# A DLRM tower on one core: upper layers in units of 64 samples with samples on the partitions, and the next piece's rows weighed before the interactions

### What is the reference?

```python
x = layer_norm(dense_t @ Wd.T, gd, bd)                      # 512 x 128
y = layer_norm(einsum('bnd,ed->bne', sparse_t, Ws), gs, bs) # 26 rows -> 128
y = layer_norm(einsum('bne,pn->bep', y, Wsi), gsi, bsi)     # 26 -> 32
T = concatenate([x[:, None, :], swapaxes(y, 1, 2)], axis=1) # 33 x 128
Z = einsum('bnd,bmd->bnm', T, T)
Zflat = Z[:, TRIL_I, TRIL_J]                                # 528
z = layer_norm(Zflat @ Wl.T, gl, bl) * mask                 # 512, first 384 used
h = concatenate([z, r_dense_t], axis=1)                     # 384 + 256
h = maximum(h @ W_top1 + b_top1, 0.0)                       # 512
h = maximum(h @ W_top2 + b_top2, 0.0)                       # 256
y = h @ W_top3                                              # 1
```

### What does the change do?

The upper layers now run for a unit of 64 samples. A unit's samples are the stationary operand, and the weights are the moving one, 256 (or 128) columns at a time: one half of the outputs lands on partitions 0 to 63, the other on 64 to 127. The result has samples on the partitions and has to be turned before the next layer (`linear_turned`, `first_turned`). The sum of squares comes from ScalarE's accumulator, with a one-column matmul that adds the two halves. The division by the deviation is moved behind the first layer and joined with the addition of the dense part; the last layer's products and sums are one VectorE instruction, and one matmul at the end gathers all answers. `weigh(i + 1)` now stands before `interact(i - 1)` in pass i, and the row variance and its root follow it on the other engines. Units start at passes 3, 5, 7 and so on.

```diff
+US = 64
+NUNIT = B // US
...
+        def started(i):
+            return (i - 3) // 2 if i >= 3 and i % 2 == 1 else None
+        def halfway(i):
+            return (i - 4) // 2 if i >= 4 and i % 2 == 0 else None
+        def ended(i):
+            return (i - 5) // 2 if i >= 5 and i % 2 == 1 else None
...
+            def linear(j, chunks):
+                for c in chunks:
...
+                    z = zr[:, j % 2, c, :] if c < QC else z9[:, samples(j)]
+                    w = wg[:, c, :] if c < QC else w9c[:]
+                    for h in range(2):
+                        got = mm(far(j)[US * h:US * (h + 1), :], z, w[:, HO * h:HO * (h + 1)], start=c == 0, stop=c == QC,
+                                 skip_group_check=True)
...
+            def linear_turned(j):
+                pe.wait_ge(l_sb, j + 1)
+                if j < LAST:
+                    pe.wait_ge(l_sq, j + 1)
+                for n in range(2):
+                    got = nc.tensor.transpose(near(j)[:, P * n:P * (n + 1)], yl[:, j % 2, P * n:P * (n + 1)], ident)
+                got.then_inc(lT_done, 1)
...
+                mm(halves(j), view["pair"], yss[:, j:j + 1], start=True, stop=True).then_inc(q_done, 1)
...
+            def first_layer(j):
+                pe.wait_ge(lT_sb, j + 1)
...
+                for c in range(NU):
+                    for h in range(2):
+                        got = mm(far(j)[US * h:US * (h + 1), :], ylT[:, j % 2, turned_chunk(c)], w1_sb[:, c, HO * h:HO * (h + 1)],
+                                 start=c == 0, stop=c == NU - 1, skip_group_check=True)
                 got.then_inc(h1_done, 1)
...
+            def second_layer(j):
...
+                for h in range(2):
+                    mm(second(j)[US * h:US * (h + 1), :], ident[:, US * h:US * (h + 1)], view["b2"], start=True, stop=False,
+                       skip_group_check=True)
+                for c in range(H1 // P):
+                    for h in range(2):
+                        got = mm(second(j)[US * h:US * (h + 1), :], h1T[:, j % 2, turned_chunk(c)], w2_sb[:, c, H2O * h:H2O * (h + 1)],
+                                 start=False, stop=c == H1 // P - 1, skip_group_check=True)
                 got.then_inc(h2_done, 1)
...
+            weigh(0)
             for i in range(NPIECE):
-                weigh(i)
+                new, half, old = started(i), halfway(i), ended(i)
                 if i >= 1:
                     if i == 1:
                         pe.wait_ge(wsg_ready, 1)
...
+                if old is not None:
+                    first_turned(old)
+                if new is not None:
+                    relay(new)
+                if half is not None:
+                    linear(half, (3, 4))
                 if i == 0:
                     pe.wait_ge(wexp_ready, 1)
                 mix(i)
...
+                if half is not None:
+                    linear_turned(half)
+                    squares_summed(half)
+                if old is not None and i < NPIECE - 1:
+                    second_layer(old)
+                if i == NPIECE - 1:
+                    biased_last()
+                    embed(i)
+                else:
+                    weigh(i + 1)
                 if i >= 1:
                     if i == 1:
                         pe.wait_ge(xsum_sb, 1)
                     interact(i - 1)
+                if i == NPIECE - 1:
+                    second_layer(old)
+                if new is not None:
+                    linear(new, (0, 1, 2))
+                if half is not None:
+                    first_layer(half)
+            linear(LAST - 1, (3, 4))
+            interact(NPIECE - 1)
+            linear_turned(LAST - 1)
+            squares_summed(LAST - 1)
+            relay(LAST)
             first_layer(LAST - 1)
...
+            linear(LAST, range(QC + 1))
+            first_turned(LAST - 1)
+            linear_turned(LAST)
+            squares_summed(LAST)
             second_layer(LAST - 1)
...
             first_layer(LAST)
+            first_turned(LAST)
             second_layer(LAST)
-            answer(LAST)
+            answers()
...
+            def linear_squares(j):
+                act.wait_ge(l_done, j + 1)
...
+                a.activation(ysq[:], far(j), ACT.Square, accum_out=yss[:, j:j + 1]).then_inc(l_sq, 1)
...
+                v.scalar_tensor_tensor(h1[:, j % 2, :], far(j), yrs[:, j:j + 1], hd[:, j, :], ALU.mult,
+                                       ALU.add).then_inc(h1_sb, 1)
...
+                v.scalar_tensor_tensor(h2[:], second(j), 0.0, view["w3"], ALU.max, ALU.mult,
+                                       accum_out=acc[:, j:j + 1]).then_inc(h2_sum, 1)
```

More of the change, by code:

```diff
@@ L19 @@
 NPIECE = B // PS
-PPB = P // PS
+RING = 8
+PPU = US // PS
 NG = PS // 4
-BG = P // 4
+UG = US // 4
 NU, ND = USED // P, DENSE // P
@@ L53, in piece_chunks, with turned_chunk @@
     return range(0, 7) if i % 2 == 0 else range(7, TW)
+def turned_chunk(c):
+    n = P * (c % 2) + US * (c // 2)
+    return slice(n, n + US)
 def partner(p, j):
@@ L89, in build @@
         w2_sb = sb("w2_sb", [P, H1 // P, H2])
+        tops_sb = sb("tops_sb", [P, sum(w for _, w in TOPS)])
         view = {}
-        for tile, parts in ((const, CONSTS), (cols, COLS)):
+        for tile, parts in ((const, CONSTS), (cols, COLS), (tops_sb, TOPS)):
             n = 0
@@ L111, in build @@
         bias = sb("bias", [P, SB * PJ])
+        sumr = sb("sumr", [P, PJ])
         gg = sb("gg", [P, QC])
@@ L181, in build, with near, far, second @@
         m_done, m_sb, n_done, n_sb, hd_done, hd_sb = map(sem, ["m_done", "m_sb", "n_done", "n_sb", "hd_done", "hd_sb"])
[L182 to L185, removed]
+        l_done, l_sq, l_sb, lT_done, lT_sb, q_done, l_std, l_inv = map(
+            sem, ["l_done", "l_sq", "l_sb", "lT_done", "lT_sb", "q_done", "l_std", "l_inv"])
+        h1_done, h1_sb, h1T_done, h1T_sb, h2_done, h2_sum, o_done, o_sb, out_done = map(
+            sem, ["h1_done", "h1_sb", "h1T_done", "h1T_sb", "h2_done", "h2_sum", "o_done", "o_sb", "out_done"])
         setup = sem("setup")
         block = ctx.enter_context(nc.Block())
[L193 to L198, removed]
+        LAST = NUNIT - 1
+        def started(i):
[4 more added lines that the diff above has]
+            return (i - 5) // 2 if i >= 5 and i % 2 == 1 else None
+        def near(j):
+            return pM[:, 0:HO] if j < LAST else pR[:, 0:HO]
+        def far(j):
+            return pM[:, HO:] if j < LAST else pU[:, HO:]
+        def second(j):
+            return pR[:, 0:H2O] if j == LAST - 2 else near(j)[:, 0:H2O]
+        def halves(j):
+            return pU[:, 0:1] if j < LAST - 1 else pY[:, 512 * (j - LAST + 1):512 * (j - LAST + 1) + 1]
+        def aside(n):
+            return pM if n < 2 else pR
         def embedded(i):
@@ L217, in bank_parts, with samples @@
                 yield c, a - lo, a - SB * m, z - a + 1
-        def samples(k):
-            return slice(P * k, P * (k + 1))
+        def samples(j):
+            return slice(US * j, US * (j + 1))
         @block.sync
@@ L256, in turn @@
                     pe.wait_ge(r_sb, i)
+                if i == 2:
+                    pe.wait_ge(b1_ready, 1)
+                if 4 <= i <= 5:
+                    pe.wait_ge(hd_sb, i - 1)
                 cs = piece_chunks(i)
@@ L281, in mix @@
                     pe.wait_ge(u_sb, i)
+                if halfway(i - 1) is not None:
+                    pe.wait_ge(l_std, halfway(i - 1) + 1)
                 both = [list(bank_parts(2 * (i % 2) + h)) for h in range(2)]
@@ L305, in biased_last @@
                 for h in range(2):
-                    mm(pV[:, 512 * h:512 * (h + 1)], ident, bias[:], start=True, stop=False, skip_group_check=True)
+                    mm(pV[:, 512 * h:512 * (h + 1)], view["bsr"][D * h:D * h + 1, :],
+                       sumr[D * h:D * h + 1, :].unsqueeze(1).to_broadcast([1, SB, PJ]), start=True, stop=False,
+                       skip_group_check=True)
             def interact(i):
@@ L311, in interact @@
                     pe.wait_ge(z_fold, i)
[L312 to L315, removed]
+                if started(i + 1) is not None:
+                    pe.wait_ge(n_sb, started(i + 1) + 1)
+                if i % PPU == 0:
+                    pe.wait_ge(xcol_sb, i // PPU + 1)
                 for g in range(NG):
@@ L323, in interact, with relay @@
                 got.then_inc(z_done, 1)
[L325 to L331, removed]
+            def relay(j):
+                pe.wait_ge(z_fold, PPU * (j + 1))
+                if j == 0:
+                    pe.wait_ge(hd_sb, 2)
+                if j == LAST:
+                    pe.wait_ge(h2_sum, LAST - 1)
+                for s in range(4):
+                    for q in range(4):
+                        got = mm(near(j)[PJ * q:PJ * (q + 1), US * s:US * (s + 1)], ident[:, PJ * s:PJ * (s + 1)],
+                                 zf[:, j % 2, SC + QC * q:SC + QC * (q + 1), :], start=True, stop=True)
```

(247 more changed lines are left out.)

182 lines of the change are left out of this document (79 added, 103 removed).

### What does the profiler show before the change?

One profiled execution on the slowest core, in us unless ns is written; L12 is line 12 of the kernel. 1 busy time (PEld: TensorE's weight loads), 2 busy tenths in 40 slices (PEclk: granted clock), 3 DMA queues, 4 the chain that ended last, 5 costly groups with the idle time before them and its releaser, 6 DMA issues.

```text
span 180.7 us, 5333 instructions
## 1 busy us (share of the span) xinstructions
PE 153.9 (85%) x2285; PEld 117.0 (65%) x2285; DVE 114.1 (63%) x246; ACT 82.9 (46%) x191; POOL 100.9 (56%) x108
## 2 busy tenths in 40 slices
PE   0798879798998989979998997999899798789264
PEld 0365333586896858868775885787497655779263
DVE  3885955986747465669686757878684876820410
ACT  3021267556376665373756636355662734220211
POOL 2778777777777777777777777777770000000000
PEclk9999987985599999999999999999999999999999
DMA  5944911111111111111111111111110000000000
GB/s 137 312 140 115 323 46 29 22 33 22 34 24 32 29 26 29 25 29 33 25 29 29 29 26 27 28 30 29 27 32 11 0 0 4 0 4 4 0 0 0
DMA packets 5945, 8.02 MB, mean 44 GB/s; under 512 B 2177, under 2 KB 3329, under 8 KB 5794
## 3 DMA queue, kind: packets, MB, share of 16 engines
q0 software_dynamic: 3328, 3.41, 9.8%
q1 hardware_dynamic: 2594, 4.27, 7.3%
HBM read 7.67 MB, written 0.00 MB: 42 GB/s over the span
## 4 chain that ended last, share of the span: by engine, by line
PE 38%; DVE 26%; ACT 17%; issue 7%; POOL 7%; DMA 3%; ACTq 0%
DVE tvar L750 7%; POOL rows L244 7%; ACT t L558 6%; DVE T L758 6%; PE pV L272 5%; PE pM L394 4%; DVE rvar L736 3%; PE pU L287 3%; PE pZ L321 3%; PE pM L352 3%; PE pY L298 3%; DVE prod L729 3%; DMA rows<-in_tables,idx 2%; PE pU L352 2%; PE pR L262 2%
## 5 line engine op out<-in xcount | busy, mean ns | idle before, releaser
L244 POOL DMA_INDIRECT rows<-in_tables,idx x104 | 100.7, 968 | 34.3 <-issue 31.4
L729 DVE TENSOR_TENSOR prod<-pV,rows 128x192 f32<-128x192 f32 (+1 forms) x32 | 10.5, 369 | 25.0 <-PE pV L272 24.9
L750 DVE TENSOR_REDUCE tvar<-t 128x32 f32<-128x1024 f32 x16 | 19.5, 1220 | 3.4 <-ACT t L558 2.4
L287 PE MATMUL pU<-wexp,rows 128*64 128x192 f32 (+4 forms) x256 | 20.2, 300 | 0.0
L298 PE MATMUL pY<-uT,wsg 64*128 64x512 f32 x60 | 18.9, 679 | 1.4 <-ACT pY L551 1.4
L551 ACT COPY pY<-bias 128x512 f32<-128x512 f32 x30 | 17.0, 601 | 6.5 <-DVE bias L870 6.0
L287 PEld LDWEIGHTS pU<-wexp,rows 128*64 128x64 f32 x256 | 17.0, 137 | 4.5 <-DVE rows L743 1.8
L758 DVE TENSOR_TENSOR T<-pY,trs 128x512 f32<-128x512 f32 x30 | 19.3, 686 | 0.5
L272 PE MATMUL pV<-gram,rowsT 64*128 64x64 f32 x208 | 16.5, 288 | 1.2 <-ACT rowsT L534 1.1
L539 ACT ACTIVATE rsd<-rvar,eps 128x7 f32<-128x7 f32 (+1 forms) x16 | 4.8, 299 | 25.8 <-DVE rvar L736 25.8
L272 PEld LDWEIGHTS pV<-gram,rowsT 64*128 64x128 f32 x208 | 14.3, 195 | 2.6 <-issue 1.2
(11 more groups left out here) (134 smaller groups left out, 222.8 us busy)
## 6 DMA issues: line engine op xcount, KB each, us to landing
rows<-in_tables,idx POOLq DMA_INDIRECT x104, 2.5
w_sb<-in_w SPq DMA_DIRECT2D x5, 256.0 KB, 3.9
wl_sb<-in_wl SPq DMA_DIRECT2D x1, 1024.0 KB, 7.4
dense_sb<-in_dense_t SPq DMA_DIRECT2D x1, 512.0 KB, 4.7
w_sb<-in_w SPq DMA_DIRECT2D x1, 512.0 KB, 5.9
const<-in_consts SPq DMA_DIRECT2D x1, 247.0 KB, 3.0
wsi_sb<-in_wsi_rows SPq DMA_DIRECT2D x1, 208.0 KB, 3.2
wd_sb<-in_wd_t SPq DMA_DIRECT2D x1, 128.0 KB, 5.0
```

The source lines that it names most:

```text
L244: pool.indirect_dma_start(out=rows[:, g, :], out_offset=None, in_=tables, in_offset=bass.IndirectOffsetOnAxis(ap=idx[:, g:g + 1], axis=0), ...
L287: got = mm(pU[D * h:D * (h + 1), PJ * a:PJ * (a + w)], rows[:, chunk(i, c), :], wexp[:, c, k:k + w, :], start=n == 0, stop=n == len(both[0 ...
L729: got = v.tensor_tensor(prod[:, h:m:2, :], pV[:, 512 * h:512 * h + D * n].rearrange("p (c d) -> p c d", d=D), rows[:, c:c + 2 * n - 1:2, : ...
L750: v.tensor_reduce(out=tvar[:], in_=t2[:], op=ALU.add, axis=AX.X).then_inc(t_var, 1)
```

### What were the times without the change?

| | |
|---|---|
| time, median of 3 runs | 182.59 us (180.91 to 183.57) |
| the profiled execution's own time | 182.46 us |
| its span | 180.7 us |
| PE, TensorE matmuls, busy | 153.9 us (85%) |
| DVE, VectorE, busy | 114.1 us (63%) |
| ACT, ScalarE, busy | 82.9 us (46%) |
| POOL, GpSimd, busy | 100.9 us (56%) |

### Faster or slower?

The edit saved 4.6% of the run time.

The kernel now takes 174.55 us, median of four runs (173.32 to 176.63), against 182.79 us before (180.91 to 183.57); the ratio is 0.954 with a 95% interval of 0.944 to 0.965. The profiled execution of the kernel after is the longest of its four (176.63 us, span 174.8 us), so the two traces differ by 5.9 us of span where the medians of all runs differ by 8.2 us.

What follows compares the result with a forecast made beforehand. PE's work was taken to bound the loop, and a serial chain the end behind the last piece. Tail 8, loop -5.5 and weighing ahead 3 made about 5.5 us less: 177 us, range 170 to 184.

Steps and rivals of the forecast that it cites:

- the work behind the last piece: Serial chain from the third block's second layer to the answer's copy: 20.8 us becoming 12 to 13, about 8 us gained.
- a unit of 64 halves most matmuls: In the chain at the end: 64 samples instead of 128 halve most matmuls and drop the 128-column reciprocal.
- The pairing pays for the doubled columns: Upper layers: twice the columns per sample, in two halves of 64 output columns; pairing roughly pays, at 1.0 ns a column.
- The waits for the squares' sums go: In the loop: 4.0 us of waits and three times 0.71 us of matmuls fall away, about 8 us with three answers.
- weighing ahead: In passes without upper work: hides the scaling chain and gives back perhaps 3 us.
- The loop's loss: One more unit (6.5 us) and 7 us of turning, bias and shorter matmuls, against 8 us saved: about 5.5 us lost.
- the way to a slower result: Paired matmuls overlap poorly, passes stall on transposes: 1.2 us more in 13 passes, about 190 us; slower by over 2% 0.15.

### Why was the prediction right, and where it was not?

**Main cause: the work behind the last piece became shorter.** With everything behind the last piece's interactions left out, the kernel before took 161.4 us instead of 181.4 (measured again beside it), the kernel after 161.4 instead of 174.2: that work costs 20.0 us before and 12.8 us after. These 7.2 us are the whole difference of the two kernels, and what is left of the kernels, the loop over the pieces, takes the same time in both. The profiled pair gives the same cause at the same size: behind the last fold (the step that ends the last piece's interactions) the chain takes 20.3 us before (158.7 to 179.1) and 13.1 us after (160.15 to 173.2), both at full clock. The forecast was 20.8 us for this chain, counted from the third block's second layer, becoming 12 to 13 us, a gain of 8 us. It held, with 7.2 to 7.3 us measured.

**Why it became shorter: the form and the smaller unit together, not the smaller number of samples alone.** The prediction said that a unit of 64 halves most matmuls. That is so in the new form: `linear` takes 2.18 us for 64 samples against 4.75 us for 128. The smaller number by itself does not do it. When the kernel before took only 64 samples through its last upper layers in the old form, with the weights stationary, `linear` took 4.70 us for 64 columns and 4.75 us for 128, 118 ns an instruction either way, and the whole kernel 182.65 us, as before. The loads of 128 stationary columns were busy 0.97 us of each 1.06 us there, so it is they, and not the streamed columns, that fit the pace. In the new form the samples are stationary and the weights move, in two halves side by side.

The Trainium skill, page "TensorE: Matmul & The Clock Gate", section "LDWEIGHTS (loading the stationary operand)", says that a load's time goes with the number of stationary columns; by its formula, as an estimate, 128 of them take 107 ns. The 118 ns from one instruction to the next are 10% above that, and the equal times for 64 and 128 moving columns agree with it. The page "TensorEngine Tiling (Array Packing)", section "When to Use Tiling", advises for a moving operand of 64 columns to swap it with the stationary one and to use two column tiles. The 2.18 us against 4.70 us agree.

The rest of the tail's gain is in the steps between. Between `linear` and the first layer, squares, their sum by two additions, root, reciprocal of 128 columns and scaling took 3.9 us before (167.15 to 171.03). Afterwards the division waits until behind the first layer, and the seventh unit's second layer fills the time in which the other engines turn the eighth's.

**The pairing pays for the doubled columns: right.** The forecast took 1.0 ns a column from the mixing. `linear` of a unit streams 2,560 columns in 2.18 us, 0.85 ns each. A first layer of 64 samples takes 1.3 to 1.5 us, half of the 2.95 us for 128.

**The waits for the squares' sums go: right in kind, too large in size.** TensorE's waits of 4.0 us for the sums of squares are gone, but the one-column matmul that replaced the summing waits 2.8 us for its bank.

**The step that failed: weighing ahead was booked as 3 us of its own, in the passes without upper work.** It is worth nothing by itself: added to the kernel before alone it gave 181.8 us against 181.4, since the weighing then waited 4.3 us for the copy of its rows. In the changed kernel it is worth far more than 3 us. With the weighing put back behind the interactions, the kernel took 188.3 us, slower than before the change. Of that, 6.1 us came from an addition of VectorE caught behind the row variance: with this addition moved out of the way it took 182.2 us, still 8.0 us more than the kernel after. It acts in the passes with upper work: between 80 and 110 us TensorE was busy 28.9 of 30 us in the kernel after and 26.7 us with the weighing put back and the addition first. Over the whole of that kernel the interactions waited 4.7 us for T, the scaled result of the embedding, and the mixing 3.7 us for scaled rows; the kernel after has neither wait. The traces are read as follows, and no run separates the two halves of it: the smaller pieces of upper work no longer cover VectorE's chains; the weighing, set between embedding and interactions, covers the one chain, and interactions and upper work behind it cover the other.

**The loop's loss was forecast as 5.5 us less 3 us.** Measured is none by the cut kernels, and 1.4 us in the profiled pair. The net is close, but by cancelling, which is luck: without the order the kernel loses 8.0 us with the addition first and 14.1 us as the steps stood, more than the 5.5 us, and the order gives all of that back, more than the 3 us. What was named as the way to a slower result, stalls at the transposes and about 190 us (its own 13 times 1.2 us on top of 177 give 192.6), is nearly what the changed kernel does with the weighing put back (188.3 us, of it 5.9 us of waits at the first layer's transposes).

What stays open: how the 7.3 us of the tail split between smaller unit and new form at full clock. With 64 samples in the old form the chain behind the last fold took 22.2 us, as its last layers ran at half clock. At the pace of its own `linear` they would have taken 4.4 us less, so 17.9 us in all, against 20.3 us for 128 samples. By that estimate the smaller number alone gives 2.5 us, and the form, together with the seventh unit's work in the gaps, the other 4.8 us. No run shows it at full clock.

### What carries over to other kernels?

Price the serial work behind the last tile by cutting it off in both kernels; an equal loop is enough where that tail falls from 20 to 13 us. A smaller batch paid on TensorE here only when the stationary side shrank with it, so look whether the weight loads are as busy as the matmuls before halving the moving columns. The same reordering was worth nothing in the old kernel and 8 us or more in the new one: what it hides depends on the work that stands between, so try it together with the change that needs it.

### What was not expected of the hardware?

With the last block cut to 64 samples in the old form, half the moving columns (64 for 128) changed the time of a chain of 32-bit matmuls with 128 stationary columns by 1% (4.70 against 4.75 us). In the same run the granted clock then fell from 1.00 through 0.84 to 0.50, the 1.2 GHz level, after a stretch (164 to 168 us) in which TensorE was busy 2.67 of 4 us; the first layer went from 2.96 us (128 columns, full clock) to 5.40 us (64 columns, half clock). In the kernel before TensorE was busy only 0.84 of 4 us from 167 to 171 us, and the clock stayed at 1.00 (columns as in the windows of the first section). Why it fell in the one and not in the other isn't shown.

```profile
167.00:171.00 4.00, 0.84 (x6) 0.52 (x4) 1.94 (x3) 0.96 (x2) 0.00 (x0) 1.00 0.00 0
```

The four runs of the kernel after line up with their mean granted clock: 0.971, 0.980, 0.990 and 0.997 went with 176.63, 174.91, 174.19 and 173.32 us, a spread of 3.3 us.
